# A block of an LSTM, a selective scan and a norm-qkv stage: adaptive rows moved into the scan's rows 29 and 30, and new orders in four stages

**Profiler page.** How to read it: one execution, slowest core, us unless ns; L and a number is a source line. 1 busy time by engine, 2 the same in 40 slices (tenths; PEclk the granted TensorE clock), 3 DMA queues, 4 the chain that set the end, 5 groups by cost and what they waited for, 6 DMA issues and landing times. The chain is left out here.

```text
span 771.7 us, 16759 instructions; the slowest of 8 cores (759.0 to 771.7 us)
## 1 busy us (share of the span) xinstructions
PE 594.1 (77%) x6028; PEld 360.6 (47%) x6028; DVE 546.1 (71%) x1127; ACT 430.0 (56%) x1180; POOL 270.1 (35%) x287
## 2 busy tenths in 40 slices
PE   4977889999949868886857878767936972553998
PEld 2545578998843322332212443215523221352887
DVE  2976678888835769899896979998563675533733
ACT  1477777777743847665843536553557954432432
POOL 0400011111101179886975969891030000000432
PEclk9979799999979999997968989999875986585999
DMA  7420000000010000000000000000799000000000
GB/s 186 125 84 3 2 4 5 4 5 4 4 46 1 0 0 1 0 0 0 1 1 0 1 0 1 0 1 0 147 306 314 2 1 1 0 0 4 1 2 15
DMA packets 12928, 24.56 MB, mean 32 GB/s; under 512 B 3232, under 2 KB 7840, under 8 KB 12832
## 3 DMA queue, kind: packets, MB, share of 16 engines
q1 hardware_dynamic: 12832, 23.34, 10.6%
HBM read 23.07 MB, written 0.26 MB: 30 GB/s over the span
## 5 line engine op out<-in xcount | busy, mean ns | idle before, releaser
L1146 POOL TENSOR_TENSOR hc<-hh,cb 128x512 f32<-128x512 f32 x126 | 164.5, 1321 | 70.3 <-DVE hh L1292 59.0
L941 PE MATMUL ps_y<-hc,ident 128*128 128x512 f32 x256 | 145.0, 663 | 22.6 <-POOL hc L1146 21.0
L1052 ACT ACTIVATE ps_a<-dt,a_neg 128x512 f32<-128x512 f32 x128 | 87.0, 689 | 48.1 <-DVE hh L1292 47.6
L941 PEld LDWEIGHTS ps_y<-hc,ident 128*128 128x128 f32 x256 | 48.1, 206 | 92.5 <-POOL hc L1146 71.5
L1292 DVE TENSOR_TENSOR_SCAN hh<-ps_a,state,bx 128x512 f32<-128x512 f32 x64 | 77.8, 1264 | 3.4 <-ACT ps_a L1052 3.0
L1292 DVE TENSOR_TENSOR_SCAN hh<-ps_a,bx 128x512 f32<-128x512 f32 x64 | 74.8, 1205 | 7.2 <-ACT ps_a L1052 7.0
L474 POOL TENSOR_TENSOR hf<-og,tc 128x62 f32<-128x62 f32 (+2 forms) x66 | 21.0, 318 | 161.1 <-ACT tc L458 115.9
L1258 DVE TENSOR_TENSOR bx<-uu,ps_r 128x1536 f32<-128x1536 f32 x31 | 54.1, 1745 | 17.7 <-ACT b L1044 17.2
L376 PE MATMUL ps_o<-h,wq 128*128 128x32 f16 (+3 forms) x1216 | 48.5, 178 | 0.0
L1044 ACT ACTIVATE b<-ps_r 128x512 f32<-128x512 f32 x31 | 18.5, 596 | 50.0 <-PE ps_r L856 50.0
L409 PE MATMUL ps_if<-h,wq 128*128 128x64 f16 (+1 forms) x1024 | 41.0, 194 | 5.2 <-DVE h L504 1.1
(11 more groups left out here) (439 smaller groups left out, 1422.2 us busy)
## 6 DMA issues: line engine op xcount, KB each, us to landing
g_h<-in_h1T SPq DMA_DIRECT2D x1, 4096.0 KB, 27.6
g_h<-in_h2T SPq DMA_DIRECT2D x1, 4096.0 KB, 38.6
w_f<-in_w_f SPq DMA_DIRECT2D x2, 1024.0 KB, 14.1
w_ada<-in_w_ada SPq DMA_DIRECT2D x1, 1536.0 KB, 7.2
xT<-in_xT SPq DMA_DIRECT2D x2, 512.0 KB, 9.8
wx<-in_Wx SPq DMA_DIRECT2D x2, 512.0 KB, 11.0
wh<-in_Wh SPq DMA_DIRECT2D x1, 1024.0 KB, 12.5
w_in<-in_w_in SPq DMA_DIRECT2D x1, 1024.0 KB, 8.8
```

The source lines that it names most:

```text
L941: nc.tensor.matmul(ps_y[:, c, :], ident[:, :], hc[:, c, :], start=False, stop=n == DS - 1, skip_group_check=True).then_inc(S["y"], 1)
L1052: nc.scalar.activation(ps_a[:, i % 2, :], dt[:, j, c, :], ACT.Exp, scale=a_neg[:, c, n:n + 1]).then_inc(S["ab"], 1)
L1146: nc.gpsimd.tensor_tensor(hc[:, c, :], hh[:, r % 2, c, :], cb[:, r % 3, :], ALU.mult).then_inc(S["hc"], 1)
```

**Starting point.**

| what | before |
|---|---|
| median of 3 runs (lowest, highest) | 771.89 us (768.78, 772.45) |
| profiled execution, its own time | 773.58 us |
| its span, slowest core (core 5) | 771.7 us |
| spans of the 8 cores | 759.0 to 771.7 us |
| busy over the span: PE, DVE, ACT, POOL | 594.1, 546.1, 430.0, 270.1 us |
| busy from 500 to 520 us: PE, DVE, ACT, POOL | 14.99, 19.68, 11.31, 18.47 us |
| granted TensorE clock from 500 to 520 us | 1.00 |
| one product (POOL), decay (ACT), scan with state (DVE) | 1321, 689, 1264 ns |
| one tile added into ps_y, near 510 us | 1.02 us (PE) |

**Reference program.**

```python
def mamba(x):                                    # x: hidden states of the LSTM
    xn = x / sqrt(mean(x * x) + 1e-6) * norm_w
    x_proj, z = split(xn @ W_in)                 # 512 channels each
    xc = silu(causal_conv4(x_proj) + conv_b)
    dt_raw, B, C = split(xc @ W_x)               # 1, 16, 16
    v = dt_raw * w_dt + b_dt
    dt = softplus(v)                             # max(v, 0) + log(1 + exp(-|v|))
    for n in range(16):                          # states
        h = scan(exp(dt * A[n]), dt * xc * B[n]) # h[t] = a[t] * h[t-1] + bx[t]
        y += h * C[n]
    return ((y + xc * D_param) * silu(z)) @ W_out + x

ada = t_emb @ w_ada + b_ada                      # six vectors of 256 channels
sh_msa, sc_msa, g_msa, sh_mlp, sc_mlp, g_mlp = split(ada)
xm = expmap0(layer_norm(logmap0(x)) * (1 + sc_msa) + sh_msa)
q, k, v = (expmap0(logmap0(xm) @ w + b) for w, b in qkv)
...
```

**Change tried.**

- The adaptive vectors are no longer spread to rows at the LSTM's end; only their sum is taken there, after the comparison. TensorE spreads them in the scan at slots 53, 55 and 57 (row 29 tiles 1 and 3, row 30 tile 1), and ScalarE copies two rows after each, one slot later, ahead of the next tile's decay.
- In the opening ScalarE gives v alone, and VectorE takes |v| = max(-v, v) from it; the decays of row 0 go into the opening's order, and the row of B for row 1 goes behind row 0.
- At row 16 the C row for row 17 goes ahead of the skips. GpSimd makes both its tiles of u after the first product.
- Behind the last scan VectorE's products follow each scan at once, and the hidden tiles go to TensorE between the last row's tiles.
- In the norm-qkv stage the takes, sums, squares, selected columns and turns change places.

```diff
@@ -586,8 +583,6 @@
             @block.vector
             def _(dve):
                 V = nc.vector
-                dve.wait_ge(ada_sum, 6 * KD * KD)
-                V.tensor_tensor(adaT[:, :], ps_ada[:, 0:6 * KD], b_ada[:, :], ALU.add).then_inc(added, 1)
                 V.memset(ones[:, :], 1.0).then_inc(compared, 1)
                 V.tensor_tensor(diff[:, 0, :, :], hf[:, :, 0:SEG - 1], start_h[:, :, 1:], ALU.subtract).then_inc(compared, 1)
                 V.tensor_tensor(diff[:, 1, :, :], gates[:, 0, 3, :, 0:SEG - 1], start_c[:, :, 1:], ALU.subtract).then_inc(compared, 1)
@@ -603,24 +598,12 @@
                                 AX.X, ALU.min).then_inc(compared, 1)
                 dve.wait_ge(counted, 1)
                 V.tensor_scalar(differs[:, :], ps_count[0:1, 0:1], P - 0.5, None, ALU.is_lt).then_inc(moved, 1)
-                dve.wait_ge(moved, 1)
-
-            @block.scalar
-            def _(act):
-                for part in range(6):
-                    act.wait_ge(spread, part // 2 + 1)
-                    nc.scalar.activation(ada[:, part, :], ROW_BANKS[part // 2][:, part % 2 * D:part % 2 * D + D], ACT.Copy,
-                                         bias=1.0 if part in (1, 4) else 0.0).then_inc(taken, 1)
-                act.wait_ge(taken, 6)
+                dve.wait_ge(ada_sum, 6 * KD * KD)
+                V.tensor_tensor(adaT[:, :], ps_ada[:, 0:6 * KD], b_ada[:, :], ALU.add).then_inc(moved, 1)
+                dve.wait_ge(moved, 2)

             @block.tensor
             def _(pe):
-                pe.wait_ge(added, 1)
-                for c in range(6 * KD):
-                    last = nc.tensor.matmul(ROW_BANKS[c // 4][:, c % 4 * P:c % 4 * P + P], adaT[:, c:c + 1].broadcast_to([P, P]),
-                                            ident[:, :], start=c % 4 == 0, stop=True, skip_group_check=True)
-                    if c % 4 == 3:
-                        last.then_inc(spread, 1)
                 pe.wait_ge(compared, 8)
                 nc.tensor.matmul(ps_count[0:1, 0:1], all_agree[:, :], ones[:, :], start=True, stop=True).then_inc(counted, 1)

...
@@ -735,7 +719,7 @@
         ps_f, ps_r, ps_a = s.ps("ps_f", [P, L]), s.ps("ps_r", [P, L]), s.ps("ps_a", [P, 2, L])
...
@@ -892,17 +872,39 @@
                                                 start=False, stop=c == CI - 1, skip_group_check=True)
                     last.then_inc(S["out"], 1)

+                def rows_of_ada(q):
+
+                    if q:
+                        pe.wait_ge(S["ada_in"], 2 * q)
+                    else:
+                        pe.wait_ge(S["z2"], CI * NCH)
+                        pe.wait_ge(S["x1"], TL)
+                    for m in range(BANK // P):
+                        last = nc.tensor.matmul(ps_f[:, m * P:(m + 1) * P],
+                                                adaT[:, q * (BANK // P) + m:q * (BANK // P) + m + 1].broadcast_to([P, P]),
+                                                ident[:, :], start=m == 0, stop=True, skip_group_check=True)
+                    last.then_inc(S["ada_row"], 1)
+
+                def hidden_tile(i):
+
+                    for k in range(KD):
+                        nc.tensor.matmul(last_bank(i)[:, k * P:(k + 1) * P], hs[NCH - 1][:, k, i * P:(i + 1) * P], ident[:, :],
+                                         start=k == 0, stop=False, skip_group_check=True)
+
+                def hidden(c):
+
+                    if c == 0:
+                        pe.wait_ge(S["ada_in"], 6)
+                        hidden_tile(0)
+                        pe.wait_ge(S["c_in"], ROWS)
+                        hidden_tile(1)
+                    elif c >= 2:
+                        pe.wait_ge(S["scan"], (ROWS - 1) * CI + c + 1)
+                        hidden_tile(c)
+
                 def project_last():

                     j = NCH - 1
-                    pe.wait_ge(S["z2"], CI * NCH)
-                    pe.wait_ge(S["x1"], j * TL)
-                    pe.wait_ge(S["c_in"], ROWS)
-                    pe.wait_ge(S["scan"], ROWS * CI)
-                    for i in range(TL):
-                        for k in range(KD):
-                            nc.tensor.matmul(last_bank(i)[:, k * P:(k + 1) * P], hs[j][:, k, i * P:(i + 1) * P], ident[:, :],
-                                             start=k == 0, stop=False, skip_group_check=True)
                     for c in range(CI):
...
@@ -933,18 +934,24 @@
                         b_row(r + 1)
                     for c in range(CI):
                         if n == 0 and j:
+                            if c == 0:
+                                c_row(r + 1)
                             skip(j, c)
+                        if r == ROWS - 1:
+                            hidden(c)
                         if r == ROWS - 1 and c >= LAST_HC:
                             pe.wait_ge(S["hc_v"], c - LAST_HC + 1)
                         else:
                             pe.wait_ge(S["hc"], r * CI + c + 1)
                         nc.tensor.matmul(ps_y[:, c, :], ident[:, :], hc[:, c, :], start=False, stop=n == DS - 1,
                                          skip_group_check=True).then_inc(S["y"], 1)
-                        if c == 1 and r + 1 < ROWS:
+                        if c == 1 and r + 1 < ROWS and (n or j == 0):
                             c_row(r + 1)
                         if j + 1 < NCH:
                             front(j + 1, n * CI + c)
                         if j:
+                            if n * CI + c in ADA:
+                                rows_of_ada(ADA.index(n * CI + c))
                             if n * CI + c in PROJ:
                                 project(j - 1, PROJ.index(n * CI + c))
                             z(j, n * CI + c)
...
@@ -1001,17 +1008,11 @@
                             act.preload_act_table_set("natural_log_exp_and_others")
                         logarithm(j, c)

-                def size(c):
+                def value(c):

                     act.wait_ge(S["dtp"], 1)
-                    nc.scalar.activation(dt[:, 0, c, :], ps_f[:, :], ACT.Abs, scale=w_dt[:, c:c + 1],
-                                         bias=b_dt[:, c:c + 1]).then_inc(S["abs"], 1)
-
-                def value(c):
-
-                    act.wait_ge(S["abs"], c + 1)
                     nc.scalar.activation(uu[:, 0, c, :], ps_f[:, :], ACT.Identity, scale=w_dt[:, c:c + 1],
-                                         bias=b_dt[:, c:c + 1]).then_inc(S["v"], 2)
+                                         bias=b_dt[:, c:c + 1]).then_inc(S["v"], 1)
...
@@ -1052,11 +1053,23 @@
                     nc.scalar.activation(ps_a[:, i % 2, :], dt[:, j, c, :], ACT.Exp,
                                          scale=a_neg[:, c, n:n + 1]).then_inc(S["ab"], 1)

+                def take_rows(q):
+
+                    act.wait_ge(S["ada_row"], q + 1)
+                    for part in (2 * q, 2 * q + 1):
+                        nc.scalar.activation(ada[:, part, :], ps_f[:, part % 2 * D:part % 2 * D + D], ACT.Copy,
+                                             bias=1.0 if part in (1, 4) else 0.0).then_inc(S["ada_in"], 1)
+
                 def c_row(r):
                     if r >= 3:
...
@@ -1064,38 +1077,41 @@
                         act.preload_act_table_set("natural_log_exp_and_others")
                 front(1, SQ)
                 act.preload_act_table_set("natural_log_exp_and_others")
-                size(0)
                 value(0)
-                for c in range(CI):
-                    exponential(0, c)
-                    if c + 1 < CI:
-                        size(c + 1)
-                    if c == 0:
-                        c_row(0)
-                    if c >= 2:
-                        decay(0, c - 2)
-                    logarithm(0, c)
-                    if c + 1 < CI:
-                        value(c + 1)
-                def take_z(c):
-
-                    act.wait_ge(S["zp"], c + 1)
-                    nc.scalar.activation(z2[:, 0, c, :], zbank(0, c), ACT.Copy).then_inc(S["z_act"], 1)
-
-                take_z(2)
-                take_z(3)
+                value(1)
+                exponential(0, 0)
+                value(2)
+                c_row(0)
+                logarithm(0, 0)
+                exponential(0, 1)
+                value(3)
+                decay(0, 0)
+                logarithm(0, 1)
+                exponential(0, 2)
+                decay(0, 1)
+                logarithm(0, 2)
+                exponential(0, 3)
+                logarithm(0, 3)
+                decay(0, 2)
+                for c in range(1, CI):
+                    take_z(c)
+                decay(0, 3)
                 for r in range(ROWS):
                     j, n = r // DS, r % DS
                     for c in range(CI):
-                        if r or c >= 2:
+                        if r:
                             decay(r, c)
-                        if c == 2 and r + 1 < ROWS:
```

(138 more changed lines are left out.)

**Predicted.** VectorE's back-to-back scans pace the scan; elsewhere chains of short steps wait across engines. Sum: 771.9 - 3.8 - 5 - 1.7 - 5 - 1 + 10.3 = 765.7 us, between 759 and 771.5.

**Effect.** Run time stayed within half a per cent, down by 0.28%.

Over 20 runs each the changed kernel took 767.62 us and the kernel before 769.72 us; the ratio is 0.9972 with a 95% interval of 0.9959 to 0.9986. That is 2.1 us less, inside the forecast range of 759 to 771.5, but within 0.5%, where the forecast had held a larger gain the likelier outcome. A few executions of either kernel (786 us and more) were several per cent slower, with half of the chip's cores at a lower granted clock, and the ratio leaves them out.

A forecast was written before the change was run, and what follows sets the result against it.

The forecast's parts named there:

- two largest gains: Opening and norm-qkv stage: each was forecast to take 5 us out of the time.
- The waits in rows 29 and 30: Scan slots 53, 55, 57: VectorE waits for adaptive rows, copies and decay, 3.2, 3.9 and 3.2 us, adding 10.3 us.
- The LSTM's end: Recurrence's end: with the count first, the flag chain's block ends near 220.6 instead of 224.4, removing 3.8 us.
- The opening: Opening: ScalarE loses four sizes and copies decays earlier, so row 0's fourth scan comes about 5 us earlier.
- Behind the last scan: After the last scan: the hidden tiles' matmuls leave the chain, saving 1.7 us.
- The C row ahead of the skips: Scan: putting the C row ahead of the skips gives perhaps 1 us.
- The norm-qkv stage: Norm-qkv stage: removing ScalarE's 4.84 us wait for selected columns, and takes one tile ahead, should give 5 us.
- its way to no gain: Norm-qkv held by transfers, opening returning only 3 us: rows 29 and 30 stalls cancel nearly all the rest, 773 us.

**Why the time fell within the forecast range although one of the two largest gains failed.**

The time fell by 2.1 us, from 769.72 to 767.62 us, where 6.2 were forecast, from 771.9 to 765.7. The main cause of so small a result is a cancellation. In the means of the eight cores the adaptive rows put 12.0 us in, 10.9 as new waits in the scan's second chunk and 1.1 behind the last scan, where TensorE's clock was lower, and all the rest took 14.5 us out (2.6 and 0.1 at the LSTM's end, 4.7 in the opening, 0.6 else in the second chunk, 2.2 behind the last scan, 0.3 and 1.3 at the norm-qkv stage, 2.7 from attention on). With the rows put back at the LSTM's end that chunk fell from 129.7 to 118.8 us; with the rows moved into the scan and nothing else changed the kernel was 1.24% slower than before (0.93 to 1.55%).

- **The waits in rows 29 and 30** were forecast as 3.2, 3.9 and 3.2 us, for ScalarE must copy each pair of rows before it makes the decay that the next scan needs, and TensorE spreads them only behind the C row or a late product. The trace has them at these three scans, behind ScalarE's decay, with 2.65, 3.95 and 5.00 us in the slowest core and 10.1 us in a core such as core 0. The mechanism was right and the total came out at 9.9 to 11.7 us against 10.3. The third was under-sized: before TensorE could make that pair it had to add two tiles whose products GpSimd made only after it had waited 3.9 us (core 0) for the row of C, which ScalarE copied behind the second pair; and in three cores TensorE's clock had fallen by then, with 5.0 us each against 3.8 to 3.9 in the others.
- **The LSTM's end** was to give 3.8 us. From the last state written by the recurrence to the opening's first square it took 11.9 us before (core 5) and 8.7 after (core 2): 3.2 us, and 3.3 in the mean of the cores. Right, a little over-sized.
- **The opening** was to bring the fourth scan 5 us earlier. With the opening alone the second chunk began 4.8 us sooner after the first square, and the whole kernel was 1.02% faster (0.72 to 1.32%), more than this term, in part since low stretches of TensorE's clock fell elsewhere. Right.
- **Behind the last scan** 1.7 us were forecast. Without the rows in the scan the stretch fell from 14.1 to 11.9 us, but the last row ahead of it took 4.4 us from its first to its last scan instead of 3.5, since one of VectorE's two products now stands between its scans: 1.3 us were gained. In the changed kernel the stretch fell to 11.9 in three cores, whose granted clock was 1.00 from the last row on, and to 13.2 to 14.8 in the five whose clock was 0.58 to 0.82 in the last row, so 13.0 in the mean and 0.2 us gained in all. Over-sized, most of it by the lower clock.
- **The C row ahead of the skips** was to give 1 us. From VectorE's product for row 17 to that for row 18 it took 12.2 to 12.4 us with it, in seven cores of the kernel with the rows back at the LSTM's end (13.0 in the eighth), and 12.3 to 12.6 without it, in the eight cores of the one with the opening alone: some 0.2 us. Over-sized.
- **The norm-qkv stage** was to give 5 us, and this is the step that failed. Its chain of work became 8.6 us shorter (48.1 to 39.5 us from the first load issue to the start of the last copy), so the reading of the chain was right, even modest. But SyncE was still issuing weight loads, and attention began 0.4 us behind the last of them in all eight cores, however early the last copy was: in the slowest core the last copy ended at 581.0 us, the last issue at 590.0, and attention began at 590.4. Over all cores 1.3 us were left. With the last three loads issued from the attention block the same stage started attention 6.4 us sooner. The trace of the kernel before could have told this. In the mean of its cores the last issue ended 46.9 us after the first and the last copy ended 49.2 after it, so a shorter chain could give back only some 2 us; and in its slowest core, core 5, the issue already ended behind the copy (SPq is SyncE's queue):

```profile
589.48 1.02 ACT L1827 ACTIVATE qT<-ps_t 128x1024 f16<-128x1024 f16 x1 [0.54 <-PE ps_t L1761]
591.22 0.86 SPq L1684 DMA_DIRECT2D g_s<-in_w_s  x1
592.45 1.28 ACT L2058 ACT_TABLE_LOAD   x1 [1.95 <-PEq L1676]
```

  The forecast named a hold of this stage, by its transfers, only as its way to no gain, with a time of 773 us; the hold came true, by the issues, and the opening's full gain and the term below kept the time under that.
- **Left out of the sum**: in the stage behind attention ScalarE now makes two squares ahead of the copy of `x_own`. Expected of it was nothing. From VectorE's first product `x<-o,nh_o` to `r_wl` it took 10.0 to 10.1 us in all eight cores before and 7.2 to 8.9 after, 2.3 us less in the mean. Before, in core 2, the squares stood behind a copy that waited for TensorE, and the product with w_o ran at 3.65 us:

```profile
629.80 0.42 DVE L2182 SCALAR_TENSOR_TENSOR x<-o,nh_o 128x256 f32<-128x256 f32 x1
...
631.44 0.60 ACT L2152 ACTIVATE x_own<-ps_xo 128x512 f32<-128x512 f32 x1 [1.25 <-PE ps_xo L2120]
631.93 0.71 ACT L2155 ACTIVATE sq_o<-x 128x256 f32<-128x256 f32 x2
...
635.19 3.65 PE L2132 MATMUL ps_po<-w_o,aT 128*128 128x256 f32 x8
...
639.83 0.69 DVE L2255 TENSOR_TENSOR r_wl<-lin,ada 128x512 f32<-128x512 f32 x1 [0.53 <-PEq L2107]
```

After, in core 3, the squares start 0.45 us behind VectorE's first product instead of 2.13, and the same eight matmuls take 1.97 us:

```profile
630.60 0.42 DVE L2213 SCALAR_TENSOR_TENSOR x<-o,nh_o 128x256 f32<-128x256 f32 x1
...
631.05 0.42 ACT L2184 ACTIVATE sq_o<-x 128x256 f32<-128x256 f32 x1
...
632.16 0.60 ACT L2186 ACTIVATE x_own<-ps_xo 128x512 f32<-128x512 f32 x1
...
634.82 1.97 PE L2163 MATMUL ps_po<-w_o,aT 128*128 128x256 f32 x8
...
637.77 0.69 DVE L2286 TENSOR_TENSOR r_wl<-lin,ada 128x512 f32<-128x512 f32 x1 [0.52 <-PEq L2138]
```

Of the 2.9 us between these two cores, 1.2 lie ahead of the matmuls and 1.7 in and behind them; the faster matmuls are TensorE at its higher clock. It was not tried by itself, but the other kernels bear it out. All five with the squares in front have them 0.5 us behind the first product in every core, also the one with the norm-qkv stage's order of before, and the stretch took 7.2 to 8.9 us there wherever the clock in attention was 0.80 or more (8.5 to 9.5 in the twelve cores where it was 0.77 or less). The three with the copy in front took 9.8 to 10.2 us in all 24 cores, 9.8 to 9.9 even in three cores whose eight matmuls took 1.97 us, so the clock alone does not bring it.

So the sum of the measured terms is -2.6 - 0.1 - 4.7 + 10.3 - 1.1 - 0.3 - 1.3 - 2.7 = -2.5 us, against the -6.2 forecast. The norm-qkv stage alone is 3.7 us short of its term of 5. The other differences nearly cancel, the unforecast 2.7 us among them, of which 0.4 stay unexplained. That the time lies within the range is in part luck: without the unforecast term the measured ones add up to 0.2 us more and no gain, and the forecast started from 771.9 us, the median of three runs, where twenty gave 769.72.

**What to carry to other kernels.**

A copy put into an engine's program order ahead of an instruction that the pacing engine needs can cost the latency of the copy's source, however idle its own engine is: ScalarE was busy 57% of the time there before (11.31 of 20 us), and each 0.66 us pair of copies cost VectorE about 3.5 us. Before a stage's chain is shortened, look at when every engine's queue ends, SyncE's issues too: what the chain gains beyond that end is given back as a wait. And small blocks of single steps, such as the 10 us behind attention, can return 2 us when one wait leaves the front of the chain.

**What the runs showed of the hardware.**

**TensorE's clock goes with its waits.** In the changed kernel's rows 29 to 31 (busy time of PE, PEld, DVE, ACT, POOL; granted clock; DMA), core 3:

```profile
498.00:507.00 9.00, 5.52 (x23) 3.31 (x23) 3.88 (x3) 1.85 (x4) 3.66 (x3) 0.95 0.01 2
507.00:514.00 7.00, 4.41 (x8) 1.40 (x7) 4.10 (x3) 2.93 (x6) 4.91 (x4) 0.50 0.00 0
```

Core 3 before, the same length of the scan:

```profile
507.00:514.00 7.00, 5.22 (x13) 1.47 (x11) 6.89 (x6) 3.65 (x6) 6.67 (x6) 1.00 0.01 2
```

The granted clock was 1.00 (2.4 GHz) while TensorE went through the rows as before, busy 5.22 of 7 us, and 0.50 (1.2 GHz) in the changed kernel. There the 0.95 of the first row puts the fall into its last microsecond, after TensorE had waited 3.1 us for GpSimd until 504.75; a further wait of 1.9 us for ScalarE fell into the low stretch. In core 0 the same 7 us had 0.76. The cores with 0.50 waited 11.6 to 11.7 us, those with 0.76 or more 9.9 to 10.1 us. The Trainium skill, "TensorE: Matmul & The Clock Gate", section "Part 1: The HAM clock gate (the "warmup" mystery)", says that the default state is throttled and activity releases the throttle; these rows agree with it, with a halved clock behind a wait.

**Issuing a load can take longer than the stage's slack.** SyncE's issue of the 16 KB table g_sc took 12.38 us and that of the 1 MB load from w3T 12.57 us with two loads of 4 MB ahead of them (core 2 of the changed kernel), and 0.57 and 0.37 us when they were issued in the attention block, 24 us behind the end of the issue ahead of them (core 3). Seven cores had 0.57 to 1.71 us for the table there and one had 4.76. The Trainium skill, "DMA: Bandwidth & Descriptors", section "Issuing engines are not separate DMA queues", calls the time to initiate a DMA usually small relative to the DMA itself; that fits the later issues, and the measurement decides for the earlier ones, where the 1 MB load was issued for 12.57 us of the 31.9 to its landing.
